# When and where the first cross attention's weights are loaded in a two-layer transformer kernel

**Profile.** The page is one execution under the profiler, slowest core; times in us unless marked ns, Lnnn a source line. Parts: engine busy times, 40 slices in busy tenths (PEclk is TensorE's granted clock), DMA queues, the critical chain, the costliest instruction groups (busy, mean ns, idle before and its releaser), DMA issues. The chain is left out here.

```text
span 1655.8 us, 60095 instructions; the slowest of 8 cores (1652.2 to 1655.8 us)
## 1 busy us (share of the span) xinstructions
PE 1459.0 (88%) x23220; PEld 1152.3 (70%) x23220; DVE 1081.6 (65%) x2632; ACT 1105.9 (67%) x5218; POOL 933.7 (56%) x1399
## 2 busy tenths in 40 slices
PE   5789999999999999999999999997396796997693
PEld 4567777777777777777777777775264484887472
DVE  4567778778777777777777777776353342335455
ACT  3778888888888888888888888885163352333362
POOL 1456777767777677776777777777232132332030
PEclk8999999999999999999999999999698676798796
DMA  6000000000000000000000000000303500000000
GB/s 178 4 6 8 9 11 6 9 9 9 11 6 11 6 9 11 6 11 6 9 11 7 11 7 9 8 7 4 89 1 108 164 1 0 1 1 1 1 1 7
DMA packets 31818, 32.07 MB, mean 19 GB/s; under 512 B 6512, under 2 KB 26928, under 8 KB 31024
## 3 DMA queue, kind: packets, MB, share of 16 engines
q1 hardware_dynamic: 31536, 28.23, 6.3%
HBM read 23.76 MB, written 0.26 MB: 15 GB/s over the span
## 5 line engine op out<-in xcount | busy, mean ns | idle before, releaser
L528 ACT ACTIVATE room<-a_s,a_shift 128x129 f32<-128x129 f32 (+1 forms) x2048 | 666.2, 360 | 24.1 <-DVE a_shift L632 24.0
L485 POOL TENSOR_TENSOR room<-room,a_rden 128x516 f32<-128x516 f32 (+1 forms) x512 | 416.8, 835 | 318.6 <-DVE a_rden L638 318.6
L528 ACT ACTIVATION_READ_ACCUMULATOR room<-a_s,a_shift 128x1 f32 x2048 | 462.1, 226 | 0.0
L631 DVE TENSOR_REDUCE a_shift<-a_s 128x4 f32<-128x516 f32 x256 | 178.0, 696 | 194.8 <-PE a_s L828 179.5
L543 ACT ACTIVATE room<-a_pt 128x512 f32<-128x512 f32 (+1 forms) x257 | 153.1, 596 | 187.6 <-PE a_pt L861 186.2
L828 PE MATMUL a_s<-a_kT,a_qT 64*64 64x128 f32 (+1 forms) x8192 | 225.6, 248 | 0.0
L495 POOL TENSOR_TENSOR a_oT_l<-room,a_oT_h 128x256 fp32r<-128x256 f32 x256 | 187.3, 732 | 20.5
L828 PEld LDWEIGHTS a_s<-a_kT,a_qT 64*64 64x64 f32 x8192 | 197.0, 135 | 0.0
L759 PE MATMUL a_work<-a_xT_h,a_wq_h 128*128 128x256 f32 x508 | 170.2, 335 | 9.9 <-DVE a_qT L605 8.5
L605 DVE TENSOR_TENSOR a_qT<-a_work,a_bq 128x512 f32<-128x512 f32 x254 | 172.7, 680 | 8.3 <-PE a_work L759 1.8
L873 PE MATMUL a_po<-room,a_v 128*64 128x256 f32 x1024 | 167.0, 404 | 6.8 <-DVE a_kT L605 3.6
(11 more groups left out here) (449 smaller groups left out, 3151.3 us busy)
## 6 DMA issues: line engine op xcount, KB each, us to landing
a_early_v<-a_v SPq DMA_DIRECT2D x64, 64.0 KB, 2.0
a_x<-x SPq DMA_DIRECT2D x16, 128.0 KB, 2.4
w_f_w<-L_ffn_w1T SPq DMA_DIRECT2D x1, 2048.0 KB, 11.2
w_f_w<-L_ffn_w3T SPq DMA_DIRECT2D x1, 2048.0 KB, 16.1
w_g_keys<-L_attn_keys SPq DMA_DIRECT2D x1, 2048.0 KB, 11.0
nx_all<-L_attn_WqT SPq DMA_DIRECT2D x1, 1536.0 KB, 13.0
room<-L_xattn_a_li_w SPq DMA_DIRECT2D x5, 256.0 KB, 6.5
nx_all<-L_attn_WqT SPq DMA_DIRECT2D x2, 256.0 KB, 6.4
```

The source lines that it names most:

```text
L485: ins = pool.tensor_tensor(tiles, tiles, rden[:, u % 2, seg:seg + 4].rearrange("p (h a) -> p h a", a=1).broadcast_to([128, 4, width]), ALU ...
L528: ins = act.activation(probs[:, u % P_RING, to:to + width], s[:, first:first + width], ACT.Exp, bias=shift[:, par, seg:seg + 1], accum_out ...
L631: dve.tensor_reduce(by_slot(0), score_tiles(u, LATE_SINK, L_W), X_AXIS, ALU.max, negate=True).then_inc(shift_ready, 1)
```

**Starting point.**

- time, median of 3 runs: 1657.45 us (1656.95 to 1658.04)
- profiled execution, its own time: 1657.55 us
- its span on core 6, the slowest: 1655.8 us
- spans of the 8 cores: 1652.2 to 1655.8 us
- busy: PE, PEld, DVE, ACT, POOL: 1459.0, 1152.3, 1081.6, 1105.9, 933.7 us
- stage borders on core 6: self attention to 1165.0, `own_tokens` from 1166.1, cross attention from 1184.6 to about 1267

**Computes.**

```python
def _L0_attn_ref(x, Wq, bq, Wk, bk, Wv, bv, Wo, bo, sinks):   # 64 heads of 64, 8 key heads
    q, k, v = (x @ W.T + b, split into heads ...)
    scores = jnp.einsum('bhqd,bhkd->bhqk', q, k) * scale
    scores = jnp.where(allowed, scores, neg)
    probs = jax.nn.softmax(jnp.concatenate([scores, sink], axis=-1), axis=-1)[..., :-1]
    return jnp.einsum('bhqk,bhkd->bhqd', probs, v).reshape(B, S, H * HD) @ Wo.T + bo

x = _layernorm(x + _L0_attn_ref(x, ...))
x = _ln(xx, ln1_g, ln1_b)                                     # in _L0_xattn_ref
x = x + _mha(x, x, a1_wq, a1_wk, a1_wv, a1_li1_w, a1_li1_b, ..., causal=True)
x = _ln(x, ln2_g, ln2_b)
return x + _mha(x, ee, a2_wq, ..., causal=False)
```

**Patch.** The keys' and queries' tiles of self attention become two halves of one tile, `a_keys_queries`, which lives until the first cross attention has ended. `second_weights` are put into that tile. SyncE issues them at the end of its part of self attention, behind a wait for the last scores, the last reader of keys and queries. `own_tokens` issues nothing more and only waits for them. `later_weights` are issued at the start of the first cross attention's stage, by the call `issue_next` that stood there already.

```diff
-def self_attention(g, nx_all, keys_d):
+def self_attention(g, nx_all, keys_d, kq):
...
-        kT = sb("kT", [128, 2, HK // 2 * W2])
+        kT = kq[:, 0:HK * W2].rearrange("p (b n) -> p b n", b=2)
...
-        qT = sb("qT", [128, 2, 4 * W2])
+        qT = kq[:, HK * W2:2 * HK * W2].rearrange("p (b n) -> p b n", b=2)
...
                         load_x(blk)
+
+                sp.wait_ge(scores_done, 4 * N)
+                g.second_weights.issue(sp)
...
-def declare_second(g, ctx):
+def declare_second(g, ctx, room):
-    w = g.second_weights = Weights(g, "second_weights", ctx)
+    w = g.second_weights = Weights(g, "second_weights", ctx, room=room)
     declare_attention(w, g.t, "b_", "L0_xattn_a1_")
...
             def _(sp):
-                g.second_weights.issue(sp)
-                g.later_weights.issue(sp)
                 g.second_weights.wait(sp)
...
             declare_first(g, first)
-            g.run_phase(lambda g: self_attention(g, nx_all, keys_d))
-            declare_second(g, first)
+            keys_queries = g.sb("a_keys_queries", [128, 4096], F32, first)
+            declare_second(g, first, keys_queries)
+            g.run_phase(lambda g: self_attention(g, nx_all, keys_d, keys_queries))
             g.run_phase(own_tokens)
+            g.next_weights = [g.later_weights]
             g.run_phase(lambda g: cross_attention(g, Cross("b_", "wide", 32 ** -0.5, nx_all, g.xc, g.nx, g.nx, mask=True, awaited=g.later_weights)))
```

**Forecast.** No tensor work but SyncE's issue of DMAs was taken to bound the kernel at `own_tokens`; 8.5 us less, minus 0.2 for a wait, gave 8.3 us and 1649.2 us, 8 in 10 between 1645.5 and 1653.5.

**Effect.** The kernel needs nearly the same time, 0.43% less.

| | before | changed |
|---|---|---|
| time, median of 6 executions of each | 1657.74 us | 1650.28 us |
| ratio, with its 95% interval | | 0.9957 [0.9945, 0.9968] |
| profiled execution: its time, span of the slowest core | 1657.55, 1655.8 us | 1649.79, 1648.0 us |
| spans of the 8 cores | 1652.2 to 1655.8 us | 1629.5 to 1648.0 us |

Leaving one execution out, in which the cores of one die ran 105 to 130 us longer, the changed kernel took 1648.42 to 1652.57 us, and the ratio is taken without it. It means 7.1 us less, with an interval of 5.3 to 9.1 us.

The account below looks back on a forecast made before the run.

Parts of the forecast that it names:

- SyncE's issue, not a landing, holds the stage: End of `own_tokens`: issue of 19 loads, until 1183.74 us, holds the stage open, not the landing of the 7 waited for.
- All 26 issues go: `own_tokens`: seven issues (3.3 us) go behind the last scores, 19 (about 14.3 us) into the cross attention, all hidden.
- 8.5 us less, 8.3 with the wait: `own_tokens`: ends with its norms at 1175.25 instead of 1183.74 us, 8.5 us less; 0.2 off for SyncE's remaining wait.
- The same cold start, only earlier: Start of cross attention: TensorE idles some 8 us less, yet starts cold as before, granted clock 0.50, then 0.98.
- 0 to 2 us for loads beside the first work: Start of cross attention: loads now run beside its first work, whose instructions may come later, costing 0 to 2 us.
- A shift may cost or give up to 3 us in the later stages: Stages behind the cross attention's start: mixed clock, cores 3.6 us apart in span, so a shift may change some 3 us.

**Why the prediction was right, and where its sizes were off.**

**The main cause.** The stage between self attention and the first cross attention was held open by SyncE, which issued 26 DMAs in it, 19 of them for later stages. Taking these out shortens it from 17.9 to 10.0 us on the mean core, and what is left is the chain of layer norms (9.1 us) and 0.9 us to the next stage. With the 19 issues alone moved out of it, the stage took 10.0 us and the kernel 1650.63 us, as with the full change (1650.28 us); with the full change and 8.7 us of needless work on VectorE put in, the stage took 18.7 us and the kernel 1659.03 us, against 1657.74 to 1658.58 us for the kernel before.

**"SyncE's issue, not a landing, holds the stage."** Right. On core 6 of the kernel before, the norms were done at 1175.25 us and the last of the seven needed loads had landed at 1176.5, but the last issue ended at 1183.74 and TensorE started at 1184.6. With only the seven needed loads moved, the 19 issues still held the stage for 13.5 us, and the kernel took 1653.99 us.

**"All 26 issues go."** Right in the sum, but it moved the seven needed loads and the 19 later ones together and didn't price the early load of the seven alone, and that is worth nothing: with the seven left in the stage, their issues and landing (the last one 4.0 to 5.8 us behind its issue) were over before the norms, which take 9.1 us, though by only 0.6 us on one core. The Trainium skill's page "DMA: Bandwidth & Descriptors", section "Rules for kernel authors", advises to issue a DMA early and to wait for it late. The trace agrees that this hides a load; it adds that it pays only where the load ends last, which the seven didn't.

**"8.5 us less, 8.3 with the wait."** Read from one core and right for it: 18.4 us there before, 10.0 us after. The 0.2 us taken off for SyncE's wait didn't show: from the end of the norms to TensorE's start it is 0.9 us now, as it was from the last issue before. The eight cores of that execution had stages of 16.2 to 19.7 us, so their gains are 6.2 to 9.8 us, 8.0 in the mean; that the core read lay near the mean was luck. The measured ratio is 7.1 us with an interval of 5.3 to 9.1, and holds both. The spread has a cause: with the 19 loads cut to 16 columns, the 26 issues took 12.7 us, 0.49 us each, and the stage 13.5 us on all cores alike; with the full data, the longest single issue took 1.1 to 3.5 us, depending on the core. So about 4.5 of the 17.9 us were issues held up behind transfers.

**"The same cold start, only earlier."** Right. The granted clock was 0.50 (1.2 GHz) when the cross attention's first matmuls ran and had reached 1.00 (2.4 GHz) some 10 us later, before and after, and the first cross attention took 77.5 us before and 77.4 after.

**"0 to 2 us for loads beside the first work."** The lower end: 0. On the slowest core the DMA engines were 86% busy from 1180 to 1190 us, the first full 10 us window of the cross attention, and the stage was no longer: 77.4 us to its closing norm, against 77.5. The 19 issues take 12.2 us there, at the start of a stage of 82, where no one waits for them.

**"A shift may cost or give up to 3 us in the later stages."** The wrong size for single cores, without effect on the slowest one here. After the change four cores ended at 1629.5 to 1631.8 us and four at 1642.5 to 1648.0: the fast ones ran the second cross attention at a granted clock of 1.00 (2.4 GHz), the slow ones at 0.81, between TensorE's levels of 1.2 and 2.4 GHz, in 78 to 80 against 88 to 89 us. The metric takes the slowest core, which still ran at 0.81. The change didn't bring this about: executions of the kernel before also have cores at 1632 to 1642 us beside a slowest of 1655 to 1659, and one of them took only 1648.03 us, with a mean granted clock of 0.946 to 0.956 on all eight cores, where the profiled one had 0.933 to 0.943. So a higher clock on every core goes with a time as short as the changed kernel's, and a single execution of each kernel can't tell the two apart. What puts a core at 0.81 stays open. The length of TensorE's pause alone doesn't: the kernel with 8.7 us put in had both kinds of cores, and so had the changed one, while the one with the 19 loads alone moved had all eight cores at 0.81 in its profiled execution.

**What to carry to other kernels.**

A stage ends when its last engine does, and the engine that only issues DMAs counts: add up its issues (here 26 of 0.49 us, plus some 4.5 us held up behind the data) and set them beside the compute chain of the stage. Put loads for later stages where the compute chain is long, and move first what nothing in this stage waits for; here two lines gave the whole gain, and the tile sharing that made an early load possible gave none. On a kernel whose metric is the slowest of several cores, read the length of a stage on every core before pricing it from one.

**What the runs showed of the hardware.**

- SyncE issued a DMA every 0.47 to 0.49 us as long as little data was queued (26 issues in 12.7 us with narrow loads). Behind loads of 256 KB, single issues took up to 3.5 us. The longest of the kernel before, on core 7, is that of a 64 KB load:

```profile
1176.08 3.53 SPq L966 DMA_DIRECT2D room<-L_xattn_a_li_b  x1
```

- Cores of one die differed in granted clock in the same stretch of the changed kernel's execution: cores 0 and 1 at 1.00 and cores 2 and 3 at 0.81 from 1330 to 1350 us, cores 4 and 5 against 6 and 7 likewise, so the split went by pairs. In another of its executions cores 0 and 1 had spans of 1636.2 and 1631.2 us and the other six 1642.0 to 1650.8. The Trainium skill's page "TensorE: Matmul & The Clock Gate", section "Part 1: The HAM clock gate", has a third state of 13/16 of 2.4 GHz beside the two levels, which it says takes the whole die. The trace agrees with the level (0.81) and not with the reach: here two cores of a die had it and two had not.
